# A transformer layer with linear attention: the attention half rebuilt with tokens on partitions

### What does this kernel compute?

```python
def _feature_map(x, rf):
    proj = jnp.einsum('bhnd,fd->bhnf', x, rf) / jnp.sqrt(jnp.float32(NUM_FEATURES))
    norm = jnp.linalg.norm(x, axis=-1, keepdims=True)
    return jnp.exp(proj - norm)
...
q_prime, k_prime = _feature_map(q, random_features), _feature_map(k, random_features)
kv = jnp.einsum('bhnf,bhnd->bhfd', k_prime, v)
normalizer = jnp.einsum('bhnf,bhf->bhn', q_prime, k_prime.sum(axis=2))
out = jnp.einsum('bhnf,bhfd->bhnd', q_prime, kv) / (normalizer[..., None] + 1e-06)
...
x = x + attention(layernorm(x))        # ends with out @ w_out.T + b_out
x = x + relu(layernorm(x) @ W1 + b1) @ W2 + b2
```

### What was edited?

The first half is written anew; the feed-forward keeps its products, with tokens instead of features on the partitions of its output. x is loaded once in float32 with tokens on partitions and stays in SBUF as the residual. The norms take `bn_stats` on VectorE, and TensorE transposes the normed tokens through one PSUM bank (`TB`). All K and V groups of the four chunks come first, the key-value sums with a column of ones for the denominator accumulate in PSUM (banks 5 to 7) over all 2,048 tokens. Then Q, the numerators, the output projection and the second norm go chunk by chunk. Large products rotate over three banks. A step is one group of eight large products, and a table (`at`, `drain`) puts the smaller work behind given steps. Weights arrive in the order of the blocks in which they are used, repacked on the host, and GpSimd adds the output biases to the resident x.

The diff, cut to its core (the old first half, lines 157 to 662 of the kernel above, is all removed):

```diff
+        xr = sbuf("xr", [128, NT * 1024], F32)
+        uT = sbuf("uT", [128, 8 * T], BF16)
...
+        kc = DH[:, 0:4096]
+        ek = DH[:, 4096:8192]
+        eks = [ek, ek1]
+        kpre = [ek[:, i * 1024:(i + 1) * 1024].bitcast(F32) for i in range(4)]
+        kp = aT[0][:, 0:4096]
+        vb = aT[1][:, 0:4160]
...
+        bank = lambda b: PS[b // 2][:, (b % 2) * 512:(b % 2) * 512 + 512]
+        TB = bank(3).bitcast(BF16)
+        NB = bank(4)
...
+        def rbank():
+            b = ring[0] % 3
+            ring[0] += 1
+            return bank(b), f"B{b}"
...
+        def xload(c, gate=()):
+            for t4 in range(4):
+                t = 4 * c + t4
+                dma("sp", xt(t), x_h[t * 128:(t + 1) * 128, :], XK(t), gate)
...
+        xload(0)
+        for j in range(8):
+            dma("pool", WA[:, j * 1024:(j + 1) * 1024], wk_h[j * 128:(j + 1) * 128, :],
+                [f"WA{j}"], ["x2a"] if j == 0 else ())
+        dma("pool", WB[:, 0:4096], wv_h[0:128, :], ["WB0"])
+        dma("pool", WB[:, 4096:8192], wv_h[128:256, :], ["WB1"], ["x7a"])
...
+        xload(1, ["WA7"])
+        xload(2, ["WB1"])
+        xload(3, ["WB1"])
+        for j in range(8):
+            dma("pool", WC[:, j * 1024:(j + 1) * 1024], wq_h[j * 128:(j + 1) * 128, :],
+                [f"WC{j}"], ["x15a"] if j == 0 else ())
...
+        def ln_stats(t):
+            q = t % 4
+            for h in range(2):
+                E("dve", lambda v, h=h: v.bn_stats(
+                    out=st[:, q * 12 + h * 6: q * 12 + h * 6 + 6],
+                    in_=xt(t)[:, h * 512:(h + 1) * 512]), [xk(t, h)], [f"st{q}_{h}"])
...
+        def ln_apply(t, bias_key=True):
+            q = t % 4
+            ub = utok[t % 2]
+            E("dve", lambda v: v.tensor_scalar(
+                out=ub[:], in0=xt(t), scalar1=mv[:, q * 2:q * 2 + 1], scalar2=rs[:, q:q + 1],
+                op0=OP.subtract, op1=OP.mult), XK(t) + [f"mv{q}", f"rs{q}"], [f"ut{t % 2}"])
+            E("pool", lambda g: g.tensor_tensor(out=xt(t), in0=xt(t), in1=bbc[:], op=OP.add),
+              ["bb"], XK(t))
...
+        def transpose8(src, skey):
+            def fn(t):
+                ins = None
+                for dc in range(8):
+                    ins = t.transpose(TB[:, dc * 128:(dc + 1) * 128],
+                                      src[:, dc * 128:(dc + 1) * 128], ident)
+                return ins
+            E("pe", fn, [skey, "cm"], ["B3"])
...
+        def ln_tr(t, eng="act"):
+            c, t4 = t // 4, t % 4
+            transpose8(utok[t % 2], f"ut{t % 2}")
+            dst = uT[:, c * 4096:(c + 1) * 4096].rearrange(
+                "p (dc t) -> p dc t", dc=8)[:, :, t4 * 128:(t4 + 1) * 128]
+            src = TB.rearrange("p (dc t) -> p dc t", dc=8)
+            if eng == "act":
...
+        def square(j):
+            sl = sqr[:, (j % 4) * 512:(j % 4 + 1) * 512]
+            src = kc[:, j * 512:(j + 1) * 512]
+            E("dve", lambda v: v.tensor_mul(sl, src, src), [f"kc{j}"], [f"sq{j % 4}"])
+
+        def qk_group(c, j, W, wkey):
+            ps, pk = rbank()
+            mms([(ps, W[:, j * 1024 + dc * 128: j * 1024 + (dc + 1) * 128], ucol(c, dc))
+                 for dc in range(8)], [pk], UK(c) + [f"{wkey}{j}"])
+            act_copy(kc[:, j * 512:(j + 1) * 512], ps, [pk], [f"kc{j}"])
+            square(j)
+
+        def nk(j, col):
+            for t4 in range(4):
+                o = NB[:, col(t4, j):col(t4, j) + 2]
+                mms([(o, sqr[:, (j % 4) * 512 + t4 * 128:(j % 4) * 512 + (t4 + 1) * 128], ob2)],
+                    ["B4"], [f"sq{j % 4}", "cm"])
+
+        kcol = lambda t4, j: (j // 4) * 32 + t4 * 8 + (j % 4) * 2
+        qcol = lambda t4, j: t4 * 16 + j * 2
...
+        def projk(c, h, t4):
+            ps, pk = rbank()
+            mms([(ps[:, i * 128:(i + 1) * 128],
+                  kc[:, (4 * h + i) * 512 + t4 * 128:(4 * h + i) * 512 + (t4 + 1) * 128], rf2)
+                 for i in range(4)], [pk], [f"kc{4 * h + i}" for i in range(4)] + ["cm"],
...
+            n2 = nrm2[:, h * 32 + t4 * 8: h * 32 + (t4 + 1) * 8]
+            E("dve", lambda v: v.scalar_tensor_tensor(
+                out=kpre[b].rearrange("p (a f) -> p a f", a=8),
+                in0=ps.rearrange("p (a f) -> p a f", a=8), scalar=0.125,
+                in1=n2[:, :, None].broadcast_to([128, 8, 64]),
+                op0=OP.mult, op1=OP.subtract), [pk, f"n2{h}"], [f"kpre{b}"])
+            act(kp[:, t4 * 1024 + h * 512: t4 * 1024 + (h + 1) * 512], kpre[b], AF.Exp,
+                [f"kpre{b}"], [f"kp{t4}_{h}"])
...
+        def v_group(c, r, t4):
+            ps, pk = rbank()
+            mms([(ps, ucol(c, dc)[:, t4 * 128:(t4 + 1) * 128],
+                  WB[:, r * 4096 + dc * 512: r * 4096 + (dc + 1) * 512]) for dc in range(8)],
...
+        def kv(c, r, t4):
...
+            for p in range(4 * r, 4 * r + 4):
+                o = bank(5 + p // 3)[:, (p % 3) * 130:(p % 3 + 1) * 130]
+                prs.append((o, kp[:, t4 * 1024 + p * 128: t4 * 1024 + (p + 1) * 128],
+                            vb[:, t4 * 1040 + p * 130: t4 * 1040 + (p + 1) * 130]))
+                sts.append(c == 0 and t4 == 0 and p % 3 == 0)
+            mms(prs, ["B5", "B6", "B7"], [f"kp{t4}_{r}", f"v{t4}_{r}"],
+                starts=sts, stops=[c == 3 and t4 == 3] * 4, skip=True)
...
+        def projq(c, j):
+            ps, pk = rbank()
+            mms([(ps, rf2, kc[:, j * 512:(j + 1) * 512])], [pk], [f"kc{j}", "cm"])
+            act(eks[c % 2][:, j * 512:(j + 1) * 512], ps, AF.Exp, [pk], [f"E{c % 2}_{j}"],
+                scale=0.125)
...
+        def num(c, t4):
...
+            for b in range(3):
+                n = 3 if b < 2 else 2
+                mms([(bank(5 + b)[:, i * 130:(i + 1) * 130],
+                      ek[:, (3 * b + i) * 512 + t4 * 128:(3 * b + i) * 512 + (t4 + 1) * 128],
+                      kvb[:, (3 * b + i) * 130:(3 * b + i + 1) * 130]) for i in range(n)],
+                    [f"B{5 + b}"], [f"E{c % 2}_{3 * b + i}" for i in range(n)] + ["kvb"],
+                    starts=[True] * n, stops=[True] * n)
...
+                o = ab[:, b * 384: b * 384 + n * 128].rearrange("p (a e) -> p a e", a=2 * n)
+                ri = dri[:, 6 * b:6 * b + 2 * n]
+                E("dve", lambda v, o=o, v4=v4, ri=ri, n=n: v.tensor_mul(
+                    o, v4[:, :, 0:64], ri[:, :, None].broadcast_to([128, 2 * n, 64])),
+                  [f"B{5 + b}", "dri"], [f"at{t4 % 2}_{b}"])
...
+        def attn_tr(c, t4):
...
+                return ins
+            E("pe", fn, [f"at{t4 % 2}_{b}" for b in range(3)] + ["cm"], ["B3"])
+            dst = aT[c % 2][:, 0:4096].rearrange(
+                "p (dc t) -> p dc t", dc=8)[:, :, t4 * 128:(t4 + 1) * 128]
+            act_copy(dst, TB.rearrange("p (dc t) -> p dc t", dc=8), ["B3"], [f"aT{c % 2}_{t4}"])
...
+        def w_group(c, t4, r):
+            t = 4 * c + t4
+            ps, pk = rbank()
+            mms([(ps, aT[c % 2][:, dc * 512 + t4 * 128: dc * 512 + (t4 + 1) * 128],
+                  WA[:, r * 4096 + dc * 512: r * 4096 + (dc + 1) * 512]) for dc in range(8)],
+                [pk], [f"aT{c % 2}_{t4}", f"WA{r}"])
+            xs = xt(t)[:, r * 512:(r + 1) * 512]
+            E("dve", lambda v: v.tensor_add(xs, xs, ps), [pk], [xk(t, r)])
...
+        for c in range(NC):
+            s0 = 16 * c
             for j in range(8):
+                at(s0 + j + 1, nk, j, kcol)
+                if j == 3:
+                    at(s0 + 4, nk_root, 0)
+                if j == 7:
+                    at(s0 + 8, nk_root, 1)
+            for t4 in range(4):
+                at(s0 + 5 + t4 // 2, projk, c, 0, t4)
+                at(s0 + 9 + t4 // 2, projk, c, 1, t4)
+                at(s0 + 8 + t4 + 1, kv, c, 0, t4)
+                at(s0 + 12 + t4 + 1, kv, c, 1, t4)
+            if c < 3:
+                first = s0 + 8 if c else s0 + 10
+                for t4 in range(4):
+                    t = 4 * (c + 1) + t4
+                    at(first + t4, ln_stats, t)
+                    at(first + t4 + 1, ln_apply, t)
+                    at(first + t4 + 2, ln_tr, t)
+        at(64, kv_out)
+        for c in range(NC):
+            sq0 = 64 + (16 * c - 8 if c else 0)
+            for j in range(8):
+                at(sq0 + j + 1, projq, c, j)
+                at(sq0 + j + 1, nk, j, qcol)
+            at(sq0 + 8, nq_root)
+            sw0 = 72 + 16 * (c - 1) + 8 if c else 72
+            for t4 in range(4):
+                n0 = (sw0 if c else 72) + 2 * t4
+                at(n0, num, c, t4)
+                at(n0 + 2, attn_tr, c, t4)
+        main = []
+        for c in range(NC):
+            for j in range(8):
+                main.append(lambda c=c, j=j: qk_group(c, j, WA, "WA"))
+            for r in range(2):
+                for t4 in range(4):
+                    main.append(lambda c=c, r=r, t4=t4: v_group(c, r, t4))
+
+        def q_main(c):
+            for j in range(8):
```

(260 more changed lines are left out.)

629 lines of the change are left out of this document (71 added, 558 removed).

### What does the profiler show before the change?

The page is one execution under the profiler, slowest core; times in us unless marked ns, Lnnn a source line. Parts: engine busy times, 40 slices in busy tenths (PEclk is TensorE's granted clock), DMA queues, the critical chain, the costliest instruction groups (busy, mean ns, idle before and its releaser), DMA issues.

```text
span 897.6 us, 10164 instructions; the slowest of 8 cores (893.2 to 897.6 us)
## 1 busy us (share of the span) xinstructions
PE 798.6 (89%) x3816; PEld 359.6 (40%) x3888; DVE 268.2 (30%) x325; ACT 241.5 (27%) x353; POOL 24.4 (3%) x34
## 2 busy tenths in 40 slices
PE   3787997997997568769899999999999999999997
PEld 1233443443434213223344444444444444444443
DVE  4053233233112366665632203022030211302113
ACT  1226236236235333333331020201202012030110
POOL 3000000000000000000000000000000000000000
PEclk9886997996997858797999999999999999999999
DMA  9991000000000293453300032500416005062204
GB/s 130 153 163 28 1 1 1 1 1 1 1 1 1 49 186 49 108 125 47 94 1 1 1 55 40 93 1 1 69 26 93 1 1 84 11 94 107 82 29 159
DMA packets 34384, 46.92 MB, mean 52 GB/s; under 512 B 1552, under 2 KB 26128, under 8 KB 34336
## 3 DMA queue, kind: packets, MB, share of 16 engines
q0 software_dynamic: 23280, 29.46, 22.3%
q1 hardware_dynamic: 11056, 16.80, 6.1%
HBM read 67.33 MB, written 8.39 MB: 84 GB/s over the span
## 4 chain that ended last, share of the span: by engine, by line
PE 80%; DMA 6%; ACT 6%; issue 4%; DVE 3%; ACTq 0%; DVEq 0%; POOLq 0%; SPq 0%
PE PB L190 27%; PE PC L190 19%; PE PD L190 17%; PE PA L190 17%; DMA xin<-xT 6%; ACT qt_sb L314 2%; DVE KV_sb L493 1%; DVE kpre L350 1%; ACT kp_c L359 0%; ACT v_c L374 0%; DVE x_sb L588 0%; DVE KV_sb L500 0%; ACT Rsb L617 0%; ACT rnq L335 0%; ACT nrmk L326 0%
## 5 line engine op out<-in xcount | busy, mean ns | idle before, releaser
L190 PE MATMUL PA<-u_sb,qt_sb 128*128 128x512 bf16 x503 | 115.3, 379 | 0.6
L190 PE MATMUL PD<-woutT_bf,qt_sb 128*128 128x512 bf16 x503 | 115.3, 379 | 0.6
L190 PE MATMUL PC<-woutT_bf,qt_sb 128*128 128x512 bf16 x501 | 114.8, 379 | 0.5
L190 PE MATMUL PB<-u_sb,qt_sb 128*128 128x512 bf16 x499 | 114.6, 379 | 0.5
L701 ACT ACTIVATE woutT_bf<-PA,b_sb 128x1024 bf16<-128x1024 f32 x32 | 35.6, 1113 | 266.1 <-PE PA L190 266.1
L731 DVE TENSOR_TENSOR x_sb<-x_sb,PC 128x1024 f32<-128x1024 f32 x24 | 29.3, 1222 | 201.0 <-PE PC L190 196.6
L190 PEld LDWEIGHTS PC<-woutT_bf,qt_sb 128*128 128x128 bf16 x512 | 50.2, 98 | 60.3
L190 PEld LDWEIGHTS PD<-woutT_bf,qt_sb 128*128 128x128 bf16 x512 | 50.2, 98 | 60.3
L190 PEld LDWEIGHTS PA<-u_sb,qt_sb 128*128 128x128 bf16 x512 | 50.1, 98 | 60.5
L190 PEld LDWEIGHTS PB<-u_sb,qt_sb 128*128 128x128 bf16 x512 | 50.0, 98 | 60.5
L190 PE MATMUL PB<-u,wq_bf 128*128 128x512 bf16 x249 | 57.8, 392 | 4.6 <-DVE u L455 4.2
(11 more groups left out here) (120 smaller groups left out, 644.5 us busy)
## 6 DMA issues: line engine op xcount, KB each, us to landing
qt_sb<-w POOLq DMA_DIRECT2D x16, 1024.0 KB, 10.7
xin<-xT SPq DMA_DIRECT2D x8, 1024.0 KB, 10.8
outT<-ostg SPq DMA_DIRECT2D x16, 512.0 KB, 2.7
xin<-xT POOLq DMA_DIRECT2D x3, 1024.0 KB, 37.0
wq_bf<-wqkvT POOLq DMA_DIRECT2D x2, 1024.0 KB, 18.1
wk_bf<-wqkvT POOLq DMA_DIRECT2D x2, 1024.0 KB, 30.3
wv_bf<-wqkvT POOLq DMA_DIRECT2D x1, 2048.0 KB, 40.1
woutT_bf<-woutT POOLq DMA_DIRECT2D x1, 2048.0 KB, 25.4
```

The source lines that it names most:

```text
L190: ins = t.matmul(oa, lh, rh, start=st, stop=sp)
```

### What were the times without the change?

| what | value |
|---|---|
| median of the timed runs | 899.02 us (lowest 898.35) |
| span of the profiled execution, slowest core | 897.6 us (the page gives no other time of it) |
| TensorE busy | 798.6 us, 89% of the span |
| VectorE busy | 268.2 us, 30% |
| ScalarE busy | 241.5 us, 27% |
| chain that ended last, by engine | TensorE 80%, DMA 6%, ScalarE 6%, issue 4%, VectorE 3% |
| mean granted clock of the cores | 0.929 to 0.935 |

### What did the forecast say?

TensorE was taken to bound the second half; the feed-forward starts near 338 us (286 products, 22 start, 30 waits and clock), then 442 us, 2 of late transposes, 4 of tail and 1.4 from span to time give 788 us, range 764 to 822.

### What happened to the run time?

Faster: a run takes 9.8% less time than it did.

The changed kernel takes 811.45 us (median of four runs, 808.84 to 812.20) against 899.18 us: a ratio of 0.9018, with a 95% interval of 0.9004 to 0.9031. One of the four runs of the kernel before was slow, at 925.47 us, and the ratio goes by the fast runs alone, whose median for that kernel is the 899.02 us given further up. The profiled execution spans 809.5 us on its slowest core, core 5.

A forecast was written before the change was run, and what follows sets the result against it.

The forecast's parts named there:

- the prices below: TensorE's products: 0.216 us per 128x512 product, 61 ns per 128x128 product, 44 ns per small sum of squares.
- all products of the new first half: Before the feed-forward: 221 us large products, 39 us transposes, key-value and numerators, 15 us feature projections, 11 us square sums; 286 us.
- The feed-forward: Second half: 2,048 products before and after, 0.216 us each, so 442 us stay whatever the first half does.
- The start: First chunk: bound by transfers at some 150 GB/s, ends near 60 us with some 35 us of work, about 22 us lost.
- The allowance of 30 us: First half after the start: 30 us for waits on three rotating banks and one transpose bank, and for clock below full.
- The way to a slower end: First half: each of 128 steps waits its full 1.0 us, clock falls to 0.84; 936 us, chance of slower 0.02.

### Why the prediction held, and where it was 23 us off

The kernel went from 899.18 to 811.45 us, and the main cause of these 88 us is the order. The small work of each chunk now stands one or two steps behind the group of large products that it needs, so that TensorE waits less and keeps more of its clock. With the same instructions, but feature projections, key-value products and numerators again in lumps at the end of each chunk, the kernel took 861.1 us instead of 811.45: 50 us of the gain are gone. (That order is near to the one of the kernel before, not the same, so the 50 us are no exact share.) With the norm in lumps as well it took 921.1 us, and was slower than the kernel before. The traces agree: ahead of the feed-forward TensorE is idle 31 us less and busy 56.5 us less than before, and fewer products explain at most 22 of the latter; the other 34 or so are the same products at a higher clock (an estimate from the prices below).

**Fewer products** were the smaller cause. The prediction priced all products of the new first half at 286 us. By the same prices the old one had about 308 us (some 1,312 large products, 283 us, and 25 us of small ones): it lost 41 us of large products and gained 23 us of transposes, beside smaller changes. That is at most 22 us. With columns worth 41 us put back the kernel took 832.6 us, 21 us more, so there about half of such a saving shows in the time. How the 38 us that the run in lumps still has over the kernel before divide between fewer products and the start, no run isolates. At the start, TensorE's idle time fell from 32.5 us in the first 104 us, 19.3 of them waiting for x, to 19.8 us in the first 62; the first chunk's Q products, which stood in those 104 us, now come later.

**The feed-forward**, forecast to keep its 442 us of products, did: the stage takes 450.0 us after and 450.5 before, and starts at 359.5 us in place of 447.1. All that was to be judged lay ahead of it.

**The start**, where 22 us were to be lost to transfers: the size was right, by luck, since the reason was wrong. The first chunk ended at 62 us, 60 had been forecast, and TensorE was idle for 19.8 us of it, but it waited for no transfer at all; 214 GB/s moved in that stretch, where the forecast had reckoned with 150. Its first large product began at 20.3 us, behind the chain of statistics, scaling and transposes of four tiles. The wait for the first scaled tile alone took 10.8 us of it, and VectorE began the statistics only at 6.8 us, after it had filled two buffers with constants; after that it waited 0.3 us for x.

**The allowance of 30 us** for waits on the few PSUM banks and for low clock is the term that was mis-sized. The feed-forward was to start at 338 us and started at 359.5, so waits and low clock took some 51 us instead of 30. The missing part is a contention that the prediction had left out: GpSimd's bias additions and VectorE's squares. Eight additions had piled up in GpSimd's queue behind loads that waited for the last tile of x. They ran for 18.45 us without a gap, and one square, 0.43 us by itself, lasted 18.27 us beside them; TensorE stood for 17.2 us and then ran slowly. With the additions left out the kernel took 786.6 us and its feed-forward began at 334.4 us, within 4 us of the forecast. With the square taking one operand from PSUM, and every addition in place, it took 793.5 us. The banks cost less: behind the first chunk TensorE waited 20.5 us for squares and 9.3 us for the one transpose bank, 2.8 us at the longest, when ScalarE had not yet copied out of it. All its other waits there came to some 10 us.

**The way to a slower end**, every one of 128 steps waiting 1.0 us at a clock of 0.84, did not come. The results of a step are not needed in that step, and behind the first chunk TensorE waited only 2.8 us, in five waits, for ScalarE's copies out of the product banks. The run with all small work in lumps, the norm too, at 921 us, shows that waits and a low clock (0.74 to 0.83 from 250 to 500 us) can make the new kernel slower than the old one, but by another way: it waited most for the norm's chain, 76.7 us, and not for product banks.

### What carries over to other kernels?

An engine's in-order queue should not hold a load that waits for something late ahead of work that others need: with the loads moved behind the additions of two chunks, the kernel took 799.0 us instead of 811.45. Work taken to GpSimd is not free for VectorE even when nobody waits for its result: look at the longest duration of an instruction, not at the mean alone. A rebuild that spreads small work over other engines should ask for its results a step or two later: in this kernel the same instructions in lumps lost over half of the gain, and with the norm in lumps all of it. Measure the order by itself in this way. What TensorE loses to waits it partly loses again to its clock, so price a wait by both.

### What did the runs show of the hardware?

A GpSimd addition that reads and writes SBUF held some forms of VectorE and not others. A product of two 16-bit operands in SBUF went from 0.43 to 2.21 us beside one addition of 2.35 us and to 18.27 us beside eight of them back to back; a `tensor_scalar` from float32 to 16 bits, both in SBUF, went from 0.81 to 2.76 us, yet with seven additions running back to back it waited for about one of them. The same product with one operand in PSUM kept its 0.69 us, and `bn_stats`, with its one operand in SBUF, kept its length too (two took 1.27 us amid the seven additions, and 1.22 to 1.29 elsewhere). The Trainium skill, "SBUF — State Buffer", section "Who interferes with whom", says that VectorE and GpSimd share one pair of SBUF ports under an exclusive lock, and that a VectorE instruction with two SBUF inputs or in a two-port mode contends for it, while one with a single SBUF input outside such a mode does not; it names `tensor_scalar` among those that can enter one. The measured forms agree, though no run shows in which mode the `tensor_scalar` ran. That a series of additions holds one square to its very end (18.27 us) goes beyond the wording of the Trainium skill there, by which whoever issues first has the pair for that whole instruction.

TensorE's granted clock was low behind its waits. After the 17.2 us hole eight large products took 3.57 us where such a group otherwise shows 1.89, nearly the factor of two between 2.4 and 1.2 GHz, and the next eight 2.37 us; the granted clock was 0.50 from 85.8 to 89.3 us, 0.76 to 91.7 us and 1.00 from there to 100 us. Far shorter pauses came ahead of a slow group too: the group at 63.09 us, which took 3.54 us at a granted clock of 0.52, came after waits of 0.52 and 1.25 us with only small products between them, and with the additions left out it took 3.35 us all the same.
